# Scores with the keys along the partitions, from queries stacked by transfers on the chip, in a gated cross-attention and feed-forward kernel

### What is the reference?

```
x  = x + tanh(g_xattn) * attention(layernorm(x), ctx, ctx)      # x 2x1024x256, ctx 2x77x256
x  = x + tanh(g_ffn)   * ffn(layernorm(x))
attention: q, k, v = queries @ Wq + bq, keys @ Wk + bk, values @ Wv + bv    # 16 heads of 16
           out = (softmax(q k^T / 4) v) @ Wo + bo
ffn:       fq4(x) = blocks of 16 rounded to a grid of FP4 values times the block's scale
           h = silu(fq4(x) @ fq4(w_gate)^T) * (fq4(x) @ fq4(w_up)^T)        # 704 wide
           out = fq4(h) @ fq4(w_down)^T
```

### What was edited?

Two tiles of the same batch now make a group, and queries are projected for 256 rows at once. The scores are computed twice: once with queries along the partitions from the rounded queries alone, only to get the maxima (4 matmuls a tile); and once with keys along the partitions. For the second, each pair of heads gets a stack of 112 rows, made by transfers within the chip: 32 rows of rounded queries, 32 of the rest, 32 of rounded queries again, and 16 of negated maxima; the matching stack of keys holds rounded keys, rounded keys, the rest, and a selector. One matmul then gives split scores less the maximum, and its exponential goes straight into the layout that the values' matmul takes as weights. A pair of heads has 2 x 77 keys: 128 go into one matmul, the remaining 26 of four pairs share another.

```diff
-            def scores(n, p, g):
-                o, hi, lo = psS[g % 2][:, 0:GW], kh[:, p, k, at:at + GW], kl[:, p, k, at:at + GW]
-                pe.matmul(o, qh[:, p, k], hi, start=True, stop=False)
-                pe.matmul(o, ql[:, p, k], hi, start=False, stop=False)
-                pe.matmul(o, qh[:, p, k], lo, start=False, stop=True).then_inc(s_sc, 1)
...
+MAXIMA = [[(0, 0, 6)], [(0, 6, 2), (1, 0, 4)], [(1, 4, 4)]]
+            def scores(n, i, o, by=None):
+                for m, hd, nh in MAXIMA[i]:
+                    ins = pe.matmul(ps[o][:, at:at + nh * S], qh[:, g % 2, m, n % 2 * P:(n % 2 + 1) * P],
+                                    kh[:, b, m, hd * S:(hd + nh) * S], start=True, stop=True)
...
+            def stack_hi(g):
+                sp.wait_ge(q_hi, g + 1)
+                upto(sp, s_scT, 5 * (g - 1))
+                for c in (0, 2):
+                    for j in range(QP):
+                        sp.dma_start(qs[32 * c:32 * c + 32, k].bitcast(F32).rearrange("r (m j) t -> r m j t", j=QP)[:, :, j],
+                                     qh[32 * j:32 * j + 32, k].bitcast(F32)).then_inc(s_qs[k], 16)
...
+            def scores_T(g, e, o, by=None):
+                for c in range(2):
+                    to = ps[o][:, c * W:(c + 1) * W]
+                    if e < QP:
+                        ins = pe.matmul(to, kst[:, b, 2 * e + c, 0:P], qs[:, k, 2 * e + c], start=True, stop=True)
+                    else:
+                        for j in range(QP):
+                            ins = pe.matmul(to, kst[:, b, c * QP + j, P:W], qs[:, k, c * QP + j], start=(j == 0),
+                                            stop=(j == QP - 1))
...
+            def exps(g, e, o):
+                act.wait_ge(s_scT, 5 * g + e + 1)
+                act.activation(pT[:, g % 2, 2 * e:2 * e + 2].rearrange("p c t -> p (c t)"), ps[o][:, :],
+                               ACT.Exp).then_inc(b_pT, 1)
```

More of the change, by code:

```diff
@@ L53 @@
 TILES = B * L // P
+GROUPS = TILES // 2
+W = 2 * P
 HPC = P // HD
[L55 to L59, removed]
+PAIRS = NH // 2
+QP = 4
+TOP = P - S
+REST = S - TOP
+SC = PAIRS + PAIRS // QP
 VW = HD + 1
+MAXROW = 96
+KROWS = MAXROW + NH
 JW = 256
@@ new lines, in _ @@
+            loads_3()
+            loads_2()
+            keys_which()
+            keys_stack(0)
+            keys_stack(1)
+            stack_hi(0)
+            stack_lo(0)
+            keys_stack(2)
+            stack_max(0)
+            stack_hi(1)
+            stack_lo(1)
+            stack_max(1)
+            stack_hi(2)
+            stack_lo(2)
+            stack_hi(3)
+            stack_max(2)
+            stack_lo(3)
+            stack_hi(4)
+            stack_lo(4)
+            store(0)
@@ new lines, in _ @@
+            store(1)
+            stack_max(3)
+            stack_max(4)
+            stack_hi(5)
+            stack_lo(5)
+            store(2)
+            store(3)
+            stack_hi(6)
+            stack_lo(6)
+            store(4)
+            stack_max(5)
+            store(5)
+            stack_hi(7)
+            stack_lo(7)
+            stack_max(6)
+            store(6)
+            stack_max(7)
+            store(7)
+            store(8)
+            store(9)
+            store(10)
@@ L351, in _ @@
+            store(11)
+            store(12)
+            store(13)
+            store(14)
+            store(15)
             sp.wait_ge(d_st, 16 * TILES)
@@ L717, in _, with last_out @@
-            head()
-            run(iteration, act)
-            tail()
+            def last_out(k, o):
+                act.wait_ge(z_hT, k + 1)
+                a, m = PARTS[k][2][0] * P, len(PARTS[k][2]) * P
+                act.activation(hT[:, LAST % 2, a:a + m], ps[o][:, 0:m], ACT.Copy).then_inc(z_hTs, 1)
+            gate_tanh()
+            xn_apply(0)
+            xn_apply(1)
+            xn_out(0, 2)
+            keys(1)
+            xn_out(1, 3)
+            q_rounded(0, 4)
+            values_out(0, 5)
@@ L1427, in _ @@
-            head()
-            run(iteration, dve)
-            tail()
+            context_out(0)
+            norm_stats(0)
+            norm_mean(0)
+            norm_stats(1)
+            norm_mean(1)
+            gate_bias()
+            keys_bias(1)
+            keys_rounded()
+            keys_compact_hi()
+            keys(0)
+            keys_rest()
+            norm_stats(2)
+            keys_compact_lo()
+            q_rest(0, 4)
+            weights_scale(0)
+            weights_scale(1)
@@ new lines, in _ @@
+            maxima(0, 0, 6)
+            maxima(0, 1, 7)
+            values_mask(0, 0)
+            weights_add(0)
+            maxima(0, 2, 2)
+            weights_sub(0)
+            weights_add(1)
+            maxima(1, 0, 3)
+            maxima(1, 1, 4)
+            weights_sub(1)
+            weights_scale(2)
+            weights_lo(0, 6)
+            weights_lo(1, 7)
+            maxima(1, 2, 5)
+            values_mask(1, 1)
+            weights_lo(2, 0)
+            weights_lo(3, 2)
+            weights_add(2)
@@ new lines, in _ @@
+            norm_stats(6)
+            q_rest(1, 5)
+            norm_stats(7)
+            x1_sum(0, 7)
+            maxima(2, 0, 3)
+            x1_stats(0)
+            maxima(2, 1, 6)
+            x1_mean(0)
+            x1_sum(1, 0)
+            maxima(2, 2, 5)
+            x1_stats(1)
+            maxima(3, 0, 7)
+            x1_mean(1)
+            maxima(3, 1, 3)
+            x_max(0)
+            maxima(3, 2, 2)
+            x_scale(0)
+            norm_mean(6)
+            x_inv(0)
+            norm_mean(7)
@@ new lines, in _ @@
+            x_a(0)
+            norm_stats(8)
+            x_max(1)
+            norm_stats(9)
+            x_scale(1)
+            norm_mean(8)
+            q_rest(2, 1)
+            maxima(4, 0, 5)
+            maxima(4, 1, 4)
+            maxima(4, 2, 6)
+            maxima(5, 0, 3)
+            maxima(5, 1, 2)
+            x_add(0)
+            x_inv(1)
+            x_sub(0)
+            x_a(1)
+            x_quant(0)
+            norm_stats(10)
+            q_rest(3, 0)
+            maxima(5, 2, 1)
@@ new lines, in _ @@
+            x_add(1)
+            x_lo(0, 7)
+            x_sub(1)
+            maxima(6, 0, 5)
+            maxima(6, 1, 4)
+            x_quant(1)
+            att_norm(2, 3)
+            maxima(6, 2, 6)
+            maxima(7, 0, 0)
+            x_lo(1, 7)
+            gated(0, 0, 2)
+            norm_mean(9)
+            hidden(0, 0, 2)
+            norm_stats(11)
+            h_max(0, 0)
+            gated(0, 1, 1)
+            norm_mean(10)
+            hidden(0, 1, 1)
+            gated(0, 2, 5)
@@ new lines, in _ @@
+            h_max(0, 1)
+            hidden(0, 2, 5)
+            gated(1, 0, 4)
+            h_max(0, 2)
+            hidden(1, 0, 4)
+            h_scale(0)
+            gated(1, 1, 3)
+            h_inv(0)
+            h_max(1, 0)
+            gated(1, 2, 6)
+            hidden(1, 1, 3)
+            hidden(1, 2, 6)
+            att_norm(3, 7)
+            h_max(1, 1)
+            h_max(1, 2)
+            norm_stats(12)
+            h_scale(1)
+            h_floor(0)
+            h_inv(1)
+            h_add(0)
@@ new lines, in _ @@
+            x1_sum(2, 6)
+            norm_mean(11)
+            x1_stats(2)
+            norm_stats(13)
+            x1_mean(2)
+            norm_mean(12)
+            h_floor(1)
+            norm_stats(14)
+            h_add(1)
+            q_rest(4, 1)
+            att_norm(4, 5)
+            att_norm(5, 4)
+            maxima(7, 1, 7)
+            x_max(2)
+            x1_sum(3, 6)
+            x_scale(2)
+            x1_stats(3)
+            x_inv(2)
+            x1_mean(3)
+            x_a(2)
@@ new lines, in _ @@
+            residual_out(0, 2)
+            norm_mean(13)
+            x_add(2)
+            maxima(7, 2, 4)
+            x_sub(2)
+            x_max(3)
+            x_quant(2)
+            x_scale(3)
+            maxima(8, 0, 7)
+            x_inv(3)
+            maxima(8, 1, 6)
+            residual_out(1, 2)
+            maxima(8, 2, 1)
+            x1_sum(4, 0)
+            x_lo(2, 5)
+            x1_stats(4)
+            x_a(3)
+            x1_mean(4)
+            x1_sum(5, 3)
+            maxima(9, 0, 7)
@@ new lines, in _ @@
+            x_add(3)
+            gated(2, 0, 2)
+            x_sub(3)
+            hidden(2, 0, 2)
+            x_max(4)
+            h_max(2, 0)
+            gated(2, 1, 1)
+            maxima(9, 1, 6)
+            hidden(2, 1, 1)
+            gated(2, 2, 4)
+            h_max(2, 1)
+            hidden(2, 2, 4)
+            maxima(9, 2, 0)
+            h_max(2, 2)
+            x_scale(4)
+            h_scale(2)
+            x_inv(4)
+            h_inv(2)
+            x1_stats(5)
+            x_quant(3)
@@ new lines, in _ @@
+            x_a(4)
+            x1_mean(5)
+            norm_stats(15)
+            norm_mean(14)
+            q_rest(5, 2)
+            h_floor(2)
+            x_lo(3, 6)
+            h_add(2)
```

(374 more changed lines are left out.)

2675 lines of the change are left out of this document (1201 added, 1474 removed).

### What did one profiled run look like?

The page is one execution under the profiler, slowest core; times in us unless marked ns, Lnnn a source line. Parts: engine busy times, 40 slices in busy tenths (PEclk is TensorE's granted clock), DMA queues, the critical chain, the costliest instruction groups (busy, mean ns, idle before and its releaser), DMA issues.

```text
span 297.4 us, 5649 instructions
## 1 busy us (share of the span) xinstructions
PE 271.2 (91%) x1634; PEld 239.6 (81%) x1634; DVE 249.3 (84%) x713; ACT 164.9 (55%) x534; POOL 132.3 (44%) x161
## 2 busy tenths in 40 slices
PE   3499996899999999999999999999999999859876
PEld 2349995899999898898989898988897998648654
DVE  1767759899999698787878787879999998999991
ACT  1145367689686547575757575655665664332321
POOL 0564527543438332354545444456444437433710
PEclk9999999899999999999999999999999999999979
DMA  4991000000000000000000000000000000000001
GB/s 100 320 367 48 1 1 0 2 0 2 2 1 2 18 2 18 3 19 0 18 0 18 0 18 0 18 0 20 1 20 1 18 2 19 0 18 2 18 18 35
DMA packets 9051, 8.54 MB, mean 29 GB/s; under 512 B 1580, under 2 KB 8775, under 8 KB 9031
## 3 DMA queue, kind: packets, MB, share of 16 engines
q1 hardware_dynamic: 7255, 7.50, 8.0%
q10 hardware_dynamic: 1776, 0.79, 1.0%
HBM read 6.19 MB, written 2.10 MB: 28 GB/s over the span
## 4 chain that ended last, share of the span: by engine, by line
PE 46%; DVE 16%; issue 16%; POOL 15%; DMA 2%; ACT 2%; SPq 0%; POOLq 0%; DVEq 0%; ACTq 0%
PE psO L1694 8%; PE psT L1700 8%; PE psO L1686 8%; POOL ha L1473 5%; POOL hq L1476 5%; PE psO L1717 4%; DVE ha L880 3%; PE psG L1609 3%; DMA X<-in_x 2%; PE psS L1652 2%; PE psG L1673 2%; PE psG L1677 2%; PE psG L1672 2%; PE psS L1655 2%; PE psS L1658 2%
## 5 line engine op out<-in xcount | busy, mean ns | idle before, releaser
L413 ACT ACTIVATE probs<-psS,negmax 128x77 f32<-128x77 f32 x256 | 60.5, 341 | 11.2 <-DVE negmax L836 11.2
L1694 PE MATMUL psO<-wdT,hT 128*128 128x256 f32 x192 | 46.5, 393 | 2.9 <-DVE X L884 2.2
L1694 PEld LDWEIGHTS psO<-wdT,hT 128*128 128x128 f32 x192 | 36.1, 196 | 9.7 <-DVE X L884 2.8
L1672 PE MATMUL psG<-wgh,xqh 128*128 128x512 f32 (+1 forms) x96 | 38.7, 404 | 4.2 <-DVE h L853 2.9
L1686 PE MATMUL psO<-vblk,pT 128*128 128x51 f32 x320 | 38.9, 274 | 0.5 <-DVE X L884 0.5
L1686 PEld LDWEIGHTS psO<-vblk,pT 128*128 128x128 f32 x320 | 38.4, 195 | 0.9 <-DVE X L884 0.9
L1473 POOL TENSOR_TENSOR ha<-hc,ha 128x704 f32<-128x704 bf16 x15 | 23.7, 1582 | 33.5 <-DVE ha L880 33.5
L1673 PE MATMUL psG<-wgl,xqh 128*128 128x512 f32 (+1 forms) x96 | 35.9, 374 | 0.0
L836 DVE TENSOR_REDUCE negmax<-psS 128x4 f32<-128x308 f32 x64 | 28.6, 469 | 6.8 <-PE psS L1658 6.5
L440 ACT ACTIVATE pT<-psT 128x512 f32<-128x512 f32 (+1 forms) x48 | 24.5, 526 | 16.7 <-PE psT L1700 16.3
L486 ACT ACTIVATE th<-psG 128x256 f32<-128x256 f32 (+1 forms) x48 | 17.5, 370 | 28.3 <-PE psG L1677 28.1
(11 more groups left out here) (117 smaller groups left out, 631.4 us busy)
## 6 DMA issues: line engine op xcount, KB each, us to landing
out_x<-X SPq DMA_DIRECT2D x16, 128.0 KB, 1.7
X<-in_x SPq DMA_DIRECT2D x2, 512.0 KB, 9.4
wraw<-in_L_ffn_w_down SPq DMA_DIRECT2D x1, 704.0 KB, 9.6
wraw<-in_L_ffn_w_gate ACTq DMA_DIRECT2D x1, 640.0 KB, 10.1
wraw<-in_L_ffn_w_up SPq DMA_DIRECT2D x1, 640.0 KB, 9.0
X<-in_x SPq DMA_DIRECT2D x4, 128.0 KB, 7.2
X<-in_x SPq DMA_DIRECT2D x2, 256.0 KB, 8.6
vblk<-in_vmask SPq DMA_DIRECT2D x2, 255.0 KB, 7.2
```

What stands on the lines that cost most here:

```text
L413: ins = act.activation(probs[:, p, hd * S:(hd + 1) * S], psS[g % 2][:, k * S:(k + 1) * S], ACT.Exp, bias=negmax[:, p, hd:hd + 1])
L1672: pe.matmul(o, xqh[:, p, k], wgh[:, k, at:at + w], start=(k == 0), stop=False)
L1694: return pe.matmul(psO[1][:, 0:D], hT[:, p, c * P:(c + 1) * P], wdT[:, c, :], start=(c == first), stop=(c == last))
```

### How long did it take before?

| | before |
|---|---|
| time, median of 3 runs (lowest to highest) | 299.29 us (298.4 to 339.51) |
| profiled execution | span 297.4 us (its own time is not listed apart) |
| TensorE matmul (PE) busy | 271.2 us, 91% |
| VectorE (DVE) busy | 249.3 us, 84% |
| ScalarE (ACT) busy | 164.9 us, 55% |
| GpSimd (POOL) busy | 132.3 us, 44% |

### What did the forecast say?

The prediction took TensorE to bound the steady stretch and VectorE the tail. From 299.3 us it took 29 us of TensorE work and added 2 us: 272 us, range 258 to 288.

### Did it help?

Change in run time: -3.7%.

| | before | after |
|---|---|---|
| time, median | 298.88 us (4 runs, 298.4 to 339.51) | 286.89 us (4 runs, 286.4 to 287.61) |
| ratio, 95% interval | | 0.963 [0.9565, 0.9694] |
| profiled execution: time, span | span 297.4 us (time not listed) | 287.09 us, span 285.3 us |
| TensorE matmul busy | 271.2 us | 246.1 us |
| VectorE busy | 249.3 us | 230.3 us |

The account below looks back on a forecast made before the run.

Parts of the forecast that it names:

- TensorE sets the period: Steady stretch: TensorE, busy 29.57 of 30 us at the full granted clock, sets about 15 us a tile.
- VectorE must allow it: Steady stretch: with both normalisations moved to ScalarE, VectorE's 12.7 us a tile falls to about 11.8, under TensorE's 13.1.
- the stacks go through the DMA engines, two tiles ahead: Steady stretch: the stacks are transferred by DMA engines busy only 3%, two tiles ahead of use.
- The case made for a slower kernel: Strict order and queued transfers: stacks 4 us late in each of eight groups return 32 us, about 304 us; slower 0.06.
- Net: 1.8 us less a tile, 29 us in sixteen: TensorE's work per tile: split scores and probability transposes lost, maxima, stacked matmuls and maxima transposes gained; 29 us saved.
- Compaction and stacking of the keys come in the head ... I put 2 us on that: Head, where VectorE also rounds the weights, with the tail staying VectorE's: 2 us added against the saving.

### Why was the prediction right in kind and wrong in size?

**Main cause of the outcome.** The kernel went from 298.88 to 286.89 us, ratio 0.963 [0.9565, 0.9694], because TensorE, which is busy for the whole of the steady stretch, has less to do: split scores and the transposes of the probabilities are gone. Between the first and the last output transfer TensorE was busy 186.2 of 196.9 us before and 165.6 of 170.1 us in the change. With the matmuls for the maxima issued three times, which gives TensorE back about as many matmuls as the split had, that stretch took 179.6 us, 9.5 more for 66 repeats of an estimated 9.8 us, and the ratio to before was 1.004 [0.9987, 1.0093]. More than half of the 26.8 us won there was given back ahead of the first output, which left 14.7 us later.

**"TensorE sets the period."** Right. From 90 to 240 us the trace after shows it busy in all of 150 us, at the full clock.

**"VectorE must allow it"** and **"the stacks go through the DMA engines, two tiles ahead."** Right. VectorE was busy 26.3 of 30 us and ended no wait of TensorE that the trace lists from 90 to 240 us. Of the transfers for the stacks, 2.0 us in the median from issue to landing, only those of the maxima, 3.1 and 3.5 us long, ended waits of TensorE: two, 4.7 us in all, both ahead of 90 us. The case made for a slower kernel, stacks late by 4 us in each of eight groups, did not come about.

**"Net: 1.8 us less a tile, 29 us in sixteen."** This term was wrong twice. Its own numbers, 3.9 + 1.5 - 1.3 - 2.3 - 0.15, give 1.65 us a tile and 26 us in all, not 29. And it multiplied counts by matmul durations, which overlap: in the trace before, the score matmuls last about 0.30 us each and start 0.14 us apart (start us, us, what).

```profile
156.41 0.39 PE L1652 MATMUL psS<-kh,qh 128*128 128x308 f32 x1
156.64 0.30 PE L1655 MATMUL psS<-kh,ql 128*128 128x308 f32 x1
156.78 0.30 PE L1658 MATMUL psS<-kl,qh 128*128 128x308 f32 x1
156.92 0.30 PE L1652 MATMUL psS<-kh,qh 128*128 128x308 f32 x1
157.06 0.30 PE L1655 MATMUL psS<-kh,ql 128*128 128x308 f32 x1
157.20 0.30 PE L1658 MATMUL psS<-kl,qh 128*128 128x308 f32 x1
157.34 0.38 PE L1700 MATMUL psT<-ident,probs 128*128 128x128 f32 x2
```

By starts, twelve of them are 1.9 us a tile, not 3.9, and ten transposes 0.9, not 1.5; the eight stacked matmuls added 0.94, not 2.3, and the four for the maxima 0.73, not 1.3. With 0.11 for the turned maxima that nets 1.0 us a tile, 16 us in sixteen, an estimate from starts in both traces. With it the same sum would have given 299.3 - 16 + 2 = 285 us, near the 286.9 measured. The Trainium skill's page "TensorE: Matmul & The Clock Gate", section "Back-to-back issue gap", says of the gap between starts: "This is what matters for sustained throughput"; the 0.14 us between starts beside durations of 0.30 agree with it.

That the stretch between first and last output became 26.8 us shorter all the same, close to the forecast, is in part luck. Split by the starts in both traces, an estimate: about 12 us are scores and probabilities, about 3 us are attention work moved ahead of the first output, about 6 us are the matmuls and transposes of the feed-forward part, nearly as many as before but closer together, and 6 us are idle time of TensorE (10.7 us before, 4.5 after). The last two were in no term of the forecast's sum. Which of the other parts of the change brought them (the free use of the PSUM banks, the order written out without a loop, the normalisations on ScalarE) was not tried.

In the head, too, something was saved that the forecast left out: the spreading of the values over the rows, twenty matmuls a batch taking 4.13 us twice at the slow pace, became eight in 1.97 us at the full one.

**"Compaction and stacking of the keys come in the head ... I put 2 us on that."** This is the other step that failed, and the one that shows in the outputs: for the head the forecast put 2 us, and the first output left 14.7 us later, at 113.1 us in place of 98.4. Up to it TensorE was busy 4.4 us less and idle 19.1 us more. Two losses were shown by runs, and neither is the one that the forecast named, though the selecting of the keys' rows, 5.7 us of VectorE's time, does stand in the chain of waits:

- VectorE's in-order list scales the output bias ahead of the keys. The load of the bias lands at 14.9 us, and VectorE stood idle for 5.7 us. With that one operation moved behind the keys and nothing else, the kernel took 278.7 us, ratio to before 0.9432 [0.9338, 0.9527], and the first output left at 107.3 us. Part of that came through the clock, which rose again at 50 us in place of 68. With the clock kept up in both cases, the later bias (and nine unread matmuls fewer) moved the first output from 107.5 to 102.8 us.
- TensorE, without much to do from 11 to 19 and from 30 to 48 us, was granted half of its clock from 34 to 68 us. Where it only waited, that cost nothing. From 51 to 67 us it was the chain: 40 values' matmuls took 8.64 us, 8 of the second query projection 3.75. With unread matmuls in its waits, enough to keep the clock at 1.00 there, and the bias left where it was, they took 4.50 and 1.97 us, the first output left at 107.5 us and the span fell from 285.3 to 279.7 us. Fewer such matmuls, with which the clock fell again in that very stretch, left the span at 284.8 us; of that kernel's four runs the one with the highest mean clock, 0.988, took 282.4 us, the others, at 0.958 to 0.964, 286.3 to 289.6.

The low clock is a loss against what the change could do, not against the kernel before. There the matmuls stood at the slow pace up to 40.8 us, though the profile prints 1.00 (the query projection's eight took 1.91 us at 24 us, and 1.06 at 158 us), 34.5 us of busy time in all, against 32.7 us in the change. What the change has more of is idle time. With both losses taken away, the first output left at 102.8 us and the span was 276.2 us, 21 us below before's 297.4. The forecast had not looked at the head's order or at TensorE's pace there; the rows read were all of the steady stretch and the tail.

**What stays open.** The last 4.4 us by which the first output is still later than before's. They are no more than the work that the new order puts ahead of it, an estimated 5 us (the query projection of three tiles more and the values of one), but no run shows it. VectorE was busy 19.66 of 20 us from 20 to 40 us in the change, 5.7 us of its head being the selecting of the keys' rows; handing that to ScalarE, with the bias later and the unread matmuls in place, gave no clear answer, as the clock fell again in that execution (four runs from 277.6 to 288.1 us). An order with the first feed-forward tile behind the scores of five tiles, as before, was not tried.

The range, 258 to 288 us, held the 286.89; the likeliest value, 272, assumed a head as good as before's, within 2 us, and a saving summed from durations.

### What carries over to other kernels?

Where one engine fills the steady stretch, work on it counts one to one (here 66 added matmuls of an estimated 9.8 us cost 9.5 us); but count its matmuls from start to start, since durations overlap and mislead on both sides of the sum. Forecast the head apart from the steady stretch: walk each engine's first twenty steps in order, and ask of each what load it waits for and what stands behind it. A long wait of TensorE in the head can cost twice where it is followed by work on the chain: here the clock was at half behind it, and 40 matmuls took 8.64 us in place of 4.50. An operation moved by five places was worth 8 us in the median (286.9 to 278.7, on two chips; 2.1% by the two ratios), part of it through the clock. And check the granted clock against the pace of like matmuls at the start of a span.

### What did the runs show of the hardware?

At the start of these traces a granted clock of 1.00 means only that nothing is recorded yet. In the kernel before, the transposes of the probabilities start 0.213 us apart up to 40.5 us and 0.109 apart from 40.8 us on, where the first clock record stands; in the change the pace doubles likewise at its first record, at 23.8 us. Nor did a busy TensorE raise the clock at once: in the kernel before it was busy 20.00 of 20 us from 20 to 40 us, all at the slow pace.

The granted clock is not a fixed property of a program. With the same 38 extra matmuls and a start some microseconds apart, it stayed up in one execution and fell to half from about 50 to 67 us in another, and the runs of those kernels spread by 7 to 11 us, where the change itself, at a mean granted clock of 0.934 in each of four executions, spread by 1.2 us. In the run with the later bias it fell once more from about 98 to 105 us, far from any visible wait: from 85 to 98 us TensorE was busy 13.00 of 13 us at 1.00, and from 95 to 105 us 10.00 of 10 us at 0.66.

```profile
95.00:105.00 10.00, 10.00 (x53) 9.35 (x53) 6.26 (x13) 2.17 (x5) 7.49 (x10) 0.66 0.33 79
```

At half the clock a busy TensorE looks full: from 51 to 68 us of the change it shows 16.42 of 17 us busy, and only the granted clock, 0.50, tells that half of that is lost.

```profile
51.00:68.00 17.00, 16.42 (x67) 14.69 (x65) 8.39 (x21) 6.06 (x15) 11.87 (x18) 0.50 0.01 1
```
